# The table of largest edge weights built in the attention scatter pass, two groups behind the messages

## The edit

The table is no longer built in the first edge pass. That pass keeps only the per-edge maximum (`ml`) and the mark of a node's first edge (`new_row`) for all columns. The scatter pass becomes a pipeline of slots with a lag of 1 for the output product, 2 for its copy out of PSUM, and 2 (`TLAG`) for the table's one-hots, scaling, products and maxima. The split of the table follows the scatter pass, and GpSimd waits for it ahead of the gathers of the next pass. One scratch tile of the scatter pass moves from the table's place to `wB`.

```diff
--- before.py
+++ after.py
-        ml = sb("ml", [P, 2, U])
+        ml = sb("ml", [P, CH])
+        new_row = sb("new_row", [P, CH])
...
-        junk = [flat(wA)[:, 0:P // 2].bitcast(bf16), cut(ar_tab, 2 * P, dt=bf16),
+        junk = [flat(wA)[:, 0:P // 2].bitcast(bf16), flat(wB)[:, 0:P].bitcast(bf16),
...
-        p0 = phase_sems("p0", "rs kvq copied prod scored oh oh16s f1 ohvs tab tabmax", "kfree var sd xn xT hT", 2, "gs gd")
-        sm = phase_sems("sm", "hmax allmax shifted exp hsum allsum tabled")
-        l0 = phase_sems("l0", "", "kfree oidx msgs sel mT mTs y ysb scat", 1)
+        p0 = phase_sems("p0", "rs kvq copied prod scored", "kfree var sd xn xT hT", 2, "gs gd")
+        sm = phase_sems("sm", "hmax allmax shifted exp hsum allsum")
+        l0 = phase_sems("l0", "oh oh16s f1 ohvs tab tabmax tabled", "kfree oidx msgs sel mT mTs y ysb scat", 1)
...
+        TLAG = 2
...
             hold(*l0.due("scat", 64 * G))
+            hold(l0["tabled"], 1)
...
@@ ScalarE, first pass
-                def scaled(g, u):
...
-                    act.wait_ge(*p0.due("oh", b + 1))
-                    act.activation(oh16, oh, ACT.Copy, scale=ABSENT).then_inc(p0["oh16s"], 1)
...
-                scaled(b, 1)
-                scaled(b, 2)
-                scaled(b, 3)
-                scaled(a, 0)
@@ ScalarE, scatter pass
-            for g in range(G):
-                act.wait_ge(*l0.due("mT", g + 1))
-                cp(hTA[:, :, :], bank(0)).then_inc(l0["mTs"], 1)
-                put_y(l0, g, RV, 1)
+            def act_l0(at):
+                a, b, t = at(0), at(1), at(TLAG)
+
+                def scaled(u):
+                    if t is not None:
+                        act.wait_ge(l0["f1"], U * t + u + 1)
+                        act.activation(ohv[:, u % 2, :], f1[:, u % 2, :], ACT.Copy, scale=col_of(ml, t, u))\
+                            .then_inc(l0["ohvs"], 1)
+
+                if (d := at(2)) is not None:
+                    put_y(l0, d, RV, 1)
+                scaled(0)
+                scaled(1)
+                if t is not None:
+                    act.wait_ge(l0["oh"], t + 1)
+                    act.activation(oh16, oh, ACT.Copy, scale=ABSENT).then_inc(l0["oh16s"], 1)
+                if b is not None:
+                    act.wait_ge(*l0.due("mT", b + 1))
+                    cp(hTA[:, :, :], bank(0)).then_inc(l0["mTs"], 1)
+                scaled(2)
+                scaled(3)
+
+            in_slots(act_l0, 2)
@@ TensorE
-                def tab(u):
-                    if b is None:
-                        return
-                    i = U * b + u
-                    if u == 0:
-                        pe.wait_ge(*p0.due("oh16s", b + 1))
-                    pe.wait_ge(*p0.due("ohvs", i + 1))
-                    if i >= 2:
-                        pe.wait_ge(*p0.due("tabmax", i - 1))
-                    o = pb[:, 6 + u % 2, 0:TF]
-                    pe.matmul(o, ones16[0:1, :], far_row, start=True, stop=False)
-                    pe.matmul(o, oh16[:, u, :], f1[:, u % 2, :], start=False, stop=False)
-                    pe.matmul(o, oh[:, u, :], ohv[:, u % 2, :], start=False, stop=True).then_inc(p0["tab"], 1)
-
                 kvq(0)
                 kvq(1)
                 if b is not None:
                     pe.wait_ge(*p0.due("xn", b + 1))
                     transposes(0, wA)
                     transposes(1, wB, p0["xT"])
-                tab(0)
                 kvq(2)
-                tab(1)
                 kvq(3)
-                tab(2)
-                tab(3)
 
             in_slots(pe_p0, 2)
 
-            for g in range(G):
-                pe.wait_ge(*l0.due("msgs", g + 1))
-                pe.wait_ge(*l0.due("sel", g + 1))
-                over_group(0, rows_at(RV, g)).then_inc(l0["mT"], 1)
-                pe.wait_ge(*l0.due("mTs", g + 1))
-                if g > 0:
-                    pe.wait_ge(*l0.due("ysb", g))
-                per_tile(1, hTA, wo[:, :]).then_inc(l0["y"], 1)
-
-            pe.wait_ge(sm["tabled"], 1)
+            def pe_l0(at):
+                a, b, t = at(0), at(1), at(TLAG)
+                if t is not None:
+                    for u in range(U):
+                        i = U * t + u
+                        if u == 0:
+                            pe.wait_ge(l0["oh16s"], t + 1)
+                        pe.wait_ge(l0["ohvs"], i + 1)
+                        if i >= 2:
+                            pe.wait_ge(l0["tabmax"], i - 1)
+                        o = pb[:, 6 + u % 2, 0:TF]
+                        pe.matmul(o, ones16[0:1, :], far_row, start=True, stop=False)
+                        pe.matmul(o, oh16[:, u, :], f1[:, u % 2, :], start=False, stop=False)
+                        pe.matmul(o, oh[:, u, :], ohv[:, u % 2, :], start=False, stop=True).then_inc(l0["tab"], 1)
+                if b is not None:
+                    pe.wait_ge(*l0.due("mTs", b + 1))
+                    if b > 0:
+                        pe.wait_ge(*l0.due("ysb", b))
+                    per_tile(1, hTA, wo[:, :]).then_inc(l0["y"], 1)
+                if a is not None:
+                    pe.wait_ge(*l0.due("msgs", a + 1))
+                    pe.wait_ge(*l0.due("sel", a + 1))
+                    over_group(0, rows_at(RV, a)).then_inc(l0["mT"], 1)
+
+            in_slots(pe_l0, 2)
+
+            pe.wait_ge(l0["tabled"], 1)
@@ VectorE
-                def one_hot(g, u):
-                    if g is not None:
-                        ts(f1[:, u % 2, :], iota_f, col_of(keyf, g, u), None, ALU.is_equal).then_inc(p0["f1"], 1)
-
                 def product(u):
                     if d is not None:
                         v.wait_ge(*p0.due("copied", U * d + u + 1))
                         tt(qs[:, u, :], pb[:, 2 + u, 0:QW], qs[:, u, :], ALU.mult).then_inc(p0["prod"], 1)
 
-                def table_max(g, u):
-                    if g is not None:
-                        i = U * g + u
-                        v.wait_ge(*p0.due("tab", i + 1))
-                        if i > 0:
-                            v.wait_ge(*p0.due("tabmax", i))
-                        tt(table, pb[:, 6 + u % 2, 0:TF], table, ALU.max).then_inc(p0["tabmax"], 1)
-
-                if b is not None:
-                    if b > 0:
-                        v.wait_ge(*p0.due("tab", U * b))
-                    for u in range(U):
-                        ins = ts(oh[:, u, :], iota_f[:, 0:P], col_of(keyp, b, u), fr[:, u:u + 1], ALU.is_equal, ALU.mult)
-                    ins.then_inc(p0["oh"], 1)
-                one_hot(b, 1)
-                table_max(d, 3)
                 if a is not None:
                     v.wait_ge(*landed(p0, "gs", a))
                     v.wait_ge(*landed(p0, "gd", a))
                     stats(ca, each(RS, a) + each(RD, a), mv, p0["var"])
                 product(0)
-                table_max(b, 0)
-                one_hot(b, 2)
                 if a is not None:
                     v.wait_ge(*p0.due("sd", a + 1))
                     scales(ca, mv, sd, 2 * U).then_inc(p0["rs"], 1)
@@ -1228,8 +1216,6 @@
                     c(tt(apart, kd_u, over_cols(cols(keyD, a)), ALU.not_equal))
                     stt(out=masked, in0=apart, scalar=-FAR, in1=EB[a % 2].rearrange("p (u c) -> p u c", u=U),
                         op0=ALU.mult, op1=ALU.add)
-                table_max(b, 1)
-                one_hot(b, 3)
                 product(2)
                 if a is not None:
                     for u in range(U):
@@ -1237,10 +1223,8 @@
                                   in1=before[:, 3 * P:4 * P], op0=ALU.is_equal, op1=ALU.mult, accum_out=rk[:, u:u + 1])
                     c(ins)
                     v.sem_inc(p0["kfree"], 1)
-                    v.tensor_reduce(out=ml[:, a % 2, :], in_=masked, axis=AX.X, op=ALU.max)
-                    c(ts(fr[:, :], rk[:, :], 0.0, None, ALU.is_equal))
-                table_max(b, 2)
-                one_hot(a, 0)
+                    v.tensor_reduce(out=cols(ml, a), in_=masked, axis=AX.X, op=ALU.max)
+                    c(ts(cols(new_row, a), rk[:, :], 0.0, None, ALU.is_equal))
                 product(3)
                 if d is not None:
                     v.wait_ge(*p0.due("prod", U * d + U))
@@ -1256,12 +1240,6 @@
             c(ts(scores, scores, rr[:, 0:1], None, ALU.add))
             v.tensor_reduce(out=hmax[:, :], in_=scores.rearrange("p c h -> p h c"), axis=AX.X, op=ALU.max)\
                 .then_inc(sm["hmax"], 1)
-            v.wait_ge(*p0.due("tabmax", U * G))
-            for k in range(3):
-                c(v.tensor_copy(tparts[:, k, :], table))
-                if k < 2:
-                    c(tt(table, table, tparts[:, k, :], ALU.subtract))
-            v.sem_inc(sm["tabled"], 1)
             over_edges = lambda t: t[:, :].unsqueeze(1).broadcast_to([P, CH, H])
             v.wait_ge(sm["allmax"], 1)
             tt(scores, scores, over_edges(hall), ALU.subtract).then_inc(sm["shifted"], 1)
@@ -1292,14 +1270,53 @@
```

(59 more changed lines are left out.)

## The program it belongs to

```python
h = relu(layernorm(x))
q, k, v = h @ Wq.T + bq, h @ Wk.T + bk, h @ Wv.T + bv
scores = einsum(q[row], k[col]) / sqrt(HD) + edge_weight + dmean @ Wd.T + bd
attn = softmax(scores, axis=0)              # over all edges
out = zeros.at[row].add(v[col] * attn)      # attention scatter
x = x + out @ Wo.T + bo
...
# third layer
m = segment_max(edge_weight, tgt)           # the table of largest edge weights
ew = exp(edge_weight - m[tgt])
...
```

## Where the time went without the edit

| what | value |
|---|---|
| time, median of 3 | 2797.86 us |
| profiled execution: own time | 2794.31 us |
| profiled execution: span | 2792.6 us |
| TensorE busy | 2109.6 us (76%) |
| VectorE busy | 1974.8 us (71%) |
| ScalarE busy | 1547.1 us (55%) |
| GpSimd busy | 1498.4 us (54%) |
| mean granted TensorE clock | 0.896 |

### Profiler output for the unedited kernel

How to read it: one execution, slowest core, us unless ns; L and a number is a source line. 1 busy time by engine, 2 the same in 40 slices (tenths; PEclk the granted TensorE clock), 3 DMA queues, 4 the chain that set the end, 5 groups by cost and what they waited for, 6 DMA issues and landing times.

```text
span 2792.6 us, 37682 instructions
## 1 busy us (share of the span) xinstructions
PE 2109.6 (76%) x9950; PEld 1350.5 (48%) x9950; DVE 1974.8 (71%) x8053; ACT 1547.1 (55%) x4384; POOL 1498.4 (54%) x1307
## 2 busy tenths in 40 slices
PE   4888868303777876565526878389999999999997
PEld 2444434102444443564523444156666666666664
DVE  7999978203665664553425777279999999999996
ACT  3766612001443443232213455189999999999995
POOL 6775035567787776777867887522222222223221
PEclk9999989656998988787767999699999999999997
DMA  6676447634998734686332333479999999999993
GB/s 191 189 208 185 120 115 167 76 27 80 146 144 131 115 59 84 163 192 131 51 37 55 53 53 52 88 187 220 227 216 222 222 222 220 220 220 223 219 217 69
DMA packets 424751, 406.05 MB, mean 145 GB/s; under 512 B 36198, under 2 KB 311385, under 8 KB 424537
## 3 DMA queue, kind: packets, MB, share of 16 engines
q0 software_dynamic: 119136, 142.89, 34.2%
q1 hardware_dynamic: 305401, 260.74, 32.9%
HBM read 195.77 MB, written 182.04 MB: 135 GB/s over the span
## 4 chain that ended last, share of the span: by engine, by line
PE 40%; POOL 28%; issue 15%; DMA 10%; DVE 6%; ACT 2%; POOLq 0%; DVEq 0%; ACTq 0%
PE pb L999 8%; PE pb L851 5%; PE pb L1032 5%; POOL sum_weighted L561 4%; POOL sum_mean L561 4%; POOL rows_val L573 4%; POOL sum_edge_mlp L561 4%; PE pb L1048 4%; PE pb L858 3%; PE pb L840 3%; PE pb L1073 3%; PE pb L1075 3%; POOL area L573 3%; PE pb L995 2%; POOL sum_attention L561 2%
## 5 line engine op out<-in xcount | busy, mean ns | idle before, releaser
L793 ACT ACTIVATE rows_dst<-rows_src,rows_val 128x128 f32<-128x128 f32 x1176 | 472.6, 488 | 1.6 <-DVE rows_val L1500 1.6
L615 POOL DMA_DIRECT2D rows_src<-sum_attention x98 | 86.8, 896 | 583.1 <-DMA rows_src<-in_x 521.0
L638 ACT ACTIVATE sd<-mv,eps 128x4 f32<-128x4 f32 (+1 forms) x125 | 37.1, 297 | 452.4 <-DVE mv L1096 452.4
L1429 DVE BATCH_NORM_STATS2 rows_val<-rows_src 128x6 f32<-128x128 f32 x1176 | 236.4, 277 | 45.4 <-DMA rows_src<-sum_attention 45.2
L835 PE MATMUL pb<-ident,wA 128*128 128x128 f32 x400 | 72.8, 312 | 234.0 <-DVE wA L1363 103.5
L561 POOL DMA_INDIRECT sum_attention<-rows_val,idxO x100 | 159.8, 1598 | 124.5 <-DMA sum_attention<-rows_val,idxO 82.3
L1032 PE MATMUL pb<-ident,rows_dst 128*128 128x128 f32 x1176 | 178.9, 275 | 47.2 <-ACT rows_dst L793 43.4
L635 ACT ACTIVATE rows_dst<-pb 128x512 f32<-128x512 f32 x271 | 158.8, 586 | 99.2 <-PE pb L851 97.0
L939 PE MATMUL pb<-area 128*128 128x396 bf16 x300 | 64.9, 340 | 181.7 <-DVE pb L1320 173.6
L561 POOL DMA_INDIRECT sum_edge_mlp<-rows_dst,idxO x100 | 162.3, 1623 | 45.0 <-issue 29.2
L561 POOL DMA_INDIRECT sum_weighted<-rows_val,idxO x100 | 159.6, 1596 | 49.8 <-issue 26.8
(11 more groups left out here) (239 smaller groups left out, 6471.1 us busy)
## 6 DMA issues: line engine op xcount, KB each, us to landing
sum_weighted<-zeros SPq DMA_DIRECT2D x18, 1430.0 KB
rows_src<-sum_weighted SPq DMA_DIRECT2D x98, 260.0 KB, 5.9
sum_attention<-bo_b SPq DMA_DIRECT2D x18, 1408.0 KB
sum_edge_mlp<-zeros SPq DMA_DIRECT2D x18, 1408.0 KB, 7.5
sum_mean<-zeros SPq DMA_DIRECT2D x18, 1408.0 KB
rows_src<-in_x SPq DMA_DIRECT2D x98, 256.0 KB, 5.9
rows_val<-sum_edge_mlp SPq DMA_DIRECT2D x98, 256.0 KB, 6.0
rows_src<-sum_attention POOLq DMA_DIRECT2D x98, 256.0 KB, 4.2
```

The costliest lines, as they stand in the source:

```text
L793: ins = act.activation(o[:, u, :], i[:, u, :], func, scale=m[:, 2, t:t + 1], bias=m[:, 3, t:t + 1])
L1429: ins = v.bn_stats(st16[g][:, tile0 + u, :], tiles[:, u, 0:C])
```

## On the chip

The edit saved 2.4% of the run time.

| | before | after |
|---|---|---|
| time, median (4 runs each) | 2797.93 us | 2729.56 us (2726.8 to 2736.73) |
| ratio | | 0.9755, 95% interval 0.9731 to 0.9779 |
| profiled execution: own time | 2794.31 us | 2726.80 us |
| profiled execution: span | 2792.6 us | 2725.1 us |
| softmax maximum starts (VectorE) | 355.0 us | 294.3 us |

The span is 67.5 us shorter. Up to the softmax maximum the kernel gains 60.7 us; from there to the first scatter 2.0 us more (24.2 us before, 22.2 us after, with the table's split gone from between them); over the scatters 2.6 us (270.8 us before, 268.2 us after, to the next pass's first gather). The remaining 2.2 us come later.

A forecast was written before the change was run, and what follows sets the result against it. Gathers were to bound the first pass and VectorE's loop the scatter pass: 295 us start, 11, 265, about 10 and 9.5 us give 591 against 650, so about 59 us off 2797.9 leaves 2739 us, range 2712 to 2770.

The forecast's parts named there:

- The first pass becomes bound by the gathers, 10.0 us a group: First edge pass: VectorE's work falls to about 7.4 us a group, so gathers bound it; last gather landed near 267 us.
- The softmax maximum near 285 us, 70 us earlier: End of the first edge pass: VectorE reaches the softmax maximum near 285 us, against 355 us before.
- A scatter-pass slot of 11.5 us, set by VectorE's loop: Scatter pass: 9.7 us of VectorE work plus a wait make 11.5 us a slot, above the scatters' 9.5 us.
- The forecast wait of the third maximum for TensorE's product: Scatter pass: the third table maximum waits for ScalarE's scaling and TensorE's product, so the slot exceeds 9.7 us, estimated 11.5.
- The end of the scatters near 591 us: Scatter pass: start about 295 us, short slots, 23 full slots, last messages and last scatter end at 591 us, against 650.
- the two short slots at the start: Start of the scatter pass: two short slots before the 23 full ones, 11 us together.
- the tail: End of the scatter pass: about 10 us until the last message group is out, then 9.5 us of scatter.
- The next pass's first gathers hide the table's split: After the scatter pass: the next pass is unchanged and its first gathers hide the table's split; no separate time given.
- Lower clock in the scatter pass as the way to a slower kernel: Scatter pass: clock 0.50 doubles TensorE's slot to 19 us, 177 us more, about 2916 us; chance of slower 0.05.
- the 9.5 us of undisturbed scatters: Scatter pass: GpSimd's 42 scatters between 550 and 650 us, other engines idle, give 9.5 us a group of four.

## Review

### Why the prediction was right, and where it was off

The main cause of the 68 us: in the first edge pass VectorE was busy 48.32 us of every 50, and it lost the table's work there. Its busy time fell from 12.1 to 7.8 us a slot (a slot is the time in which each engine does its share for one group); the instructions taken away add up to 5.5 us, but neighbours overlap. In the scatter pass the same work fills time in which nothing but GpSimd's scatters ran. With VectorE's table work alone put back in the first pass, the kernel took 0.9970 of the time before; with TensorE's table products alone put back there, 0.9815; with the whole change, 0.9755. With the table left out of both passes it took 0.9774, so where the table now stands it costs nothing that these runs resolve. The scatter pass rewritten in slots without moving the table took 1.0001.

- **The first pass becomes bound by the gathers, 10.0 us a group: right for most of it.** GpSimd issues 40 gathers in 50 us from 60 to 260 us, and its last gather ended at 268.2 us; the forecast had it landed near 267 us. VectorE's work was 7.8 us a slot, where 7.4 had been forecast; both lie below the 10.0 us of the gathers.
- **The softmax maximum near 285 us, 70 us earlier: mis-sized.** It came at 294.3 us, 60.7 us earlier. The forecast had 18 us between the last gather and the maximum, without rows for them, and 27 us passed. The statistics of the last group began at 270.84 us, some 4 us later than the forecast's landing, and from there to the maximum it took 23.5 us: one full slot of 10.3 us, two slots of 6.0 and 6.3 us in which the pipeline drains, and 1.8 us. VectorE is busy only 7.73 us in the first of these slots and 2.18 us in each of the other two. The chain of waits runs there through TensorE's transposes and its products for the scores, and through ScalarE's copies of them. So the term that was too small is this end of the pass, where VectorE's work alone does not set the time. Here are five slots of the first pass of the kernel after, cut at the starts of VectorE's score reduction (stretch, length, busy us and count of PE, PEld, DVE, ACT and POOL, granted clock, DMA share, GB/s); the last three lead from the last group's statistics to the maximum:

```profile
66.01:74.93 8.92, 5.71 (x29) 3.92 (x28) 7.78 (x33) 5.98 (x20) 6.79 (x8) 1.00 0.84 263
239.01:249.33 10.32, 8.79 (x29) 5.96 (x29) 7.79 (x33) 6.17 (x20) 7.88 (x9) 0.67 0.73 229
...
269.95:280.25 10.30, 8.77 (x30) 6.08 (x30) 7.73 (x34) 6.05 (x20) 0.00 (x0) 0.69 0.00 2
280.25:286.27 6.02, 5.15 (x27) 3.60 (x26) 2.18 (x7) 3.17 (x13) 0.00 (x0) 1.00 0.96 271
286.27:292.58 6.31, 4.78 (x20) 3.07 (x20) 2.18 (x7) 2.80 (x11) 0.00 (x0) 1.00 0.07 9
```

- **What the forecast left out: TensorE's clock in the first pass.** It looked for a lower clock in the scatter pass only. With its table products gone TensorE has gaps in the first pass, and between 210 and 260 us its granted clock was 0.74, where the kernel before had 1.00. The first two slots above hold the same work, with VectorE busy 7.8 us in both: at a granted clock of 1.00 the slot took 8.9 us, at 0.67 it took 10.3 us, more than the 10.0 us of the gathers. Slots that were granted 0.80 to 0.84 took 8.9 to 9.1 us, where no gather was waited for. The slots of 10.3 us come from 239 us on, after TensorE had stood idle for 6.4 us until 227.95 us. Of the 9 us that the maximum came late, the one slot behind the last gather accounts for 10.3 - 8.9 = 1.4 us, and those ahead of it may hold part of the 4 us by which the last group's statistics were late; the two draining slots ran at 1.00. That is an estimate from these slots, as no run held the clock, so the clock's share of the miss stays open. With the products put back the clock stood at 1.00, but TensorE was then full, and the maximum came later, at 307.6 us. The two levels show in neighbouring products of TensorE's timeline:

```profile
236.01 0.72 PE L894 MATMUL pb<-wkv,hTB 128*128 128x272 f32 x2
236.58 0.41 PE L895 MATMUL pb<-wq,hTA 128*128 128x144 f32 x2
...
238.79 1.27 PE L894 MATMUL pb<-wkv,hTB 128*128 128x272 f32 x2
239.86 0.68 PE L895 MATMUL pb<-wq,hTA 128*128 128x144 f32 x2
```

From the start of such a pair to the start of the next product 0.57 us pass in the first case and 1.07 us in the second, a factor of 1.9. The Trainium skill ("TensorE: Matmul & The Clock Gate", the table of the two states) names an idle state at 1.2 GHz and a busy one at 2.4 GHz; the trace agrees, with a factor near two.
- **A scatter-pass slot of 11.5 us, set by VectorE's loop: the mechanism right, the size 0.9 us too large.** The slot was 10.56 us. The forecast wait of the third maximum for TensorE's product is there, 1.22 us in each slot, but VectorE is busy only 42.64 us of 50, 9.0 us a slot, where 9.7 had been summed: the table's instructions were counted at 5.1 us a group and added 4.4 to the 4.6 of the messages. Over 23 slots that gave back 22 us.
- **The end of the scatters near 591 us: 584 us.** Lost were 9 us at the maximum, 3 us in the two short slots at the start (301.80 to 315.69 us, where 11 us had been counted) and 6 us in the tail (558 to 584 us, where 19.5 had been counted). Gained were 22 us from the full slots and 2.5 us between the maximum and the first messages (7.5 us, where 10 had been counted), a stretch that no longer holds the table's split. In the tail the next-to-last scatter group landed 11.13 us after its last scatter began, the last group 3.67 us after:

```profile
562.62 11.13 DMA sum_attention<-rows_val,idxO
...
580.07 3.67 DMA sum_attention<-rows_val,idxO
```

The first fills of `sum_weighted`, 1430 KB each, were issued at 556.64 and 562.65 us, as the last selection frees the keys. The kernel before had the same event, with fills issued at 507.59 and 513.92 us:

```profile
510.18 11.77 DMA sum_attention<-rows_val,idxO
```

That the fills cause it is read from these times and was not tried.
- **The next pass's first gathers hide the table's split: the split is hidden, but not there.** GpSimd waits for the split ahead of those gathers, so they cannot hide it. It ran at 575.1 to 577.8 us, under the last group of scatters, which landed at 583.7 us.
- **Lower clock in the scatter pass as the way to a slower kernel: did not happen.** TensorE was busy 44.7 us of 50 there at a granted clock of 1.00.
- **What the prediction did not see: the scatter pass was no shorter before than it is now.** It took the slot of 11.5 us as a cost against the 9.5 us of undisturbed scatters. But the scatters of the kernel before were not undisturbed on average: 270.8 us for 25 groups is 10.8 us a group, above the new slot of 10.56 us. The 9.5 us were read from the quiet half, after the fills. So the main part of the gain was forecast by its mechanism, while the total of 68 us against a forecast of 59 is the balance of the misses above, which partly cancel.

The Trainium skill ("Perfetto Trace Analysis", "DMA Instruction — SWDGE (GPSIMD)") says that the interval shown for a DMA issued by GpSimd ends when its descriptors are generated, not when the data has moved. The trace agrees: in the quiet half of the kernel before a scatter shows 1.55 us, yet the last one of a group landed 3.2 to 3.4 us after its start, and GpSimd stood idle about 2.5 us before the next group. Reading GpSimd's busy share alone, 62.5 us in 100, would have shown room that was not there.

### What to carry to other kernels

Look for a stage where an engine is full beside one where only a chain of DMAs runs, and move work that is needed later from the first to the second; the slot of the second may grow up to the mean pace of its DMA chain, and that mean is to be taken over the whole stage, not over its quietest part. When the fullest engine is relieved, count for the new slot, and for the draining slots at the end, what the others need as well, and TensorE's part at the clock that it may then be granted. An experiment that puts back one engine's share of the moved work at a time, without its waits, tells which relief paid.

### What the runs showed of the hardware

With its table products TensorE ran the first pass at a granted clock of 1.00, busy 42.24 us of 50, which is 10.6 us of a slot of 12.5. Without them it was granted 0.89, 0.80, 0.84 and 0.74 in the four stretches of 50 us from 60 to 260 us. The products taken away were 4 x 1.2 = 4.8 us a slot at full clock: in the timeline of the scatter pass the first product of one tile starts at 401.33 us and that of the next at 402.54 us. In a slot that was granted 1.00 TensorE was then busy 5.7 us, the whole 4.8 less. In slots that were granted 0.67 it was busy 8.8 us, so there it gave back about 3 of the 4.8 us by running slower. With products on constant operands put back, the clock was 1.00 again in all four stretches.
